# Swapping stationary and moving operand in the one-hot matmuls that build the expert lists

**Trace summary.** How to read it: one execution, slowest core, us unless ns; L and a number is a source line. 1 busy time by engine, 2 the same in 40 slices (tenths; PEclk the granted TensorE clock), 3 DMA queues, 4 the chain that set the end, 5 groups by cost and what they waited for, 6 DMA issues and landing times. The chain is left out here.

```text
span 5480.0 us, 99852 instructions
## 1 busy us (share of the span) xinstructions
PE 4749.5 (87%) x28132; PEld 3779.1 (69%) x28132; DVE 3895.5 (71%) x5271; ACT 3816.2 (70%) x7601; POOL 3515.0 (64%) x3015
## 2 busy tenths in 40 slices
PE   7888689998788789898898988988889888898987
PEld 5777467776676467667676676766767667676676
DVE  7777531011554689888888888888888788888887
ACT  4555032221112798898898899888889889888896
POOL 1112021100552488888798898987889889798898
PEclk9999769999899899999999999999999999999999
DMA  2111222221543122223232232322323223232232
GB/s 69 49 46 51 103 35 64 67 59 53 126 113 78 57 78 91 88 78 94 75 92 88 80 94 78 94 92 72 94 78 94 87 76 96 72 93 89 79 94 76
DMA packets 284947, 437.19 MB, mean 80 GB/s; under 512 B 36413, under 2 KB 130493, under 8 KB 283741
## 3 DMA queue, kind: packets, MB, share of 16 engines
q1 hardware_dynamic: 274397, 403.43, 24.2%
q0 software_dynamic: 9984, 27.28, 3.0%
HBM read 377.12 MB, written 53.48 MB: 79 GB/s over the span
## 5 line engine op out<-in xcount | busy, mean ns | idle before, releaser
L1847 POOL TENSOR_TENSOR mb_hC<-mb_h,mb_C 128x512 f32<-128x512 f32 x2048 | 2625.1, 1313 | 484.9 <-PE mb_ps_y L1594 450.6
L1976 ACT ACTIVATE mb_dA<-mb_delta,mb_A 128x512 f32<-128x512 f32 x1664 | 1175.9, 715 | 111.2 <-DVE mb_h L2139 107.5
L1594 PE MATMUL mb_ps_y<-mb_ident,mb_hC 128*128 128x128 f32 x8192 | 1239.8, 279 | 13.9 <-POOL mb_hC L1847 13.3
L1944 ACT ACTIVATE mb_X<-mb_duT,mb_Bt 128x256 f32<-128x256 f32 x2496 | 1161.7, 499 | 0.1
L1575 PE MATMUL mb_ps_d<-mb_ident,mb_X 128*128 128x128 f32 x4992 | 878.6, 287 | 294.6 <-DVE mb_h L2139 252.0
L1575 PEld LDWEIGHTS mb_ps_d<-mb_ident,mb_X 128*128 128x128 f32 x4992 | 614.7, 145 | 723.5 <-DVE mb_h L2139 454.6
L2139 DVE TENSOR_TENSOR_SCAN mb_h<-mb_dA,mb_hl,mb_ps_d 128x512 f32<-128x512 f32 x832 | 1021.7, 1264 | 95.4 <-PE mb_ps_d L1577 57.6
L2139 DVE TENSOR_TENSOR_SCAN mb_h<-mb_dA,mb_ps_d 128x512 f32<-128x512 f32 x832 | 974.5, 1204 | 117.6 <-PE mb_ps_d L1577 92.3
L1594 PEld LDWEIGHTS mb_ps_y<-mb_ident,mb_hC 128*128 128x128 f32 x8192 | 991.2, 145 | 54.9 <-issue 24.8
L1577 PE MATMUL mb_ps_d<-mb_diagB,mb_duT 128*128 128x128 f32 x3328 | 667.5, 284 | 0.0
L1577 PEld LDWEIGHTS mb_ps_d<-mb_diagB,mb_duT 128*128 128x128 f32 x3328 | 527.2, 200 | 0.0
(11 more groups left out here) (252 smaller groups left out, 7286.9 us busy)
## 6 DMA issues: line engine op xcount, KB each, us to landing
mb_C<-mb_BC_dram SPq DMA_DIRECT2D x1024, 256.0 KB, 3.2
ew_w<-in_L_ffn_w_dram SPq DMA_DIRECT2D x16, 1024.0 KB, 7.9
mb_B<-mb_BC_dram SPq DMA_DIRECT2D x48, 256.0 KB, 3.6
y_dram<-ex_o SPq DMA_DIRECT2D x72, 128.0 KB, 1.7
att_x<-in_x_dram SPq DMA_DIRECT2D x8, 1024.0 KB, 5.7
x_dram<-att_x SPq DMA_DIRECT2D x64, 128.0 KB, 1.7
xn_dram<-att_xn SPq DMA_DIRECT2D x64, 128.0 KB, 1.8
gr_x<-x_dram SPq DMA_DIRECT2D x8, 1024.0 KB, 7.9
```

Source lines behind the costliest of these rows:

```text
L1594: last = T_.matmul(ps_y[:, i, q * P:q * P + P], hC[:, m % RC, q * P:q * P + P], ident[:, :], is_transpose=True, start=False, stop=(s == NS ...
L1847: G(hC[:, m % RC, :], h[:, m % RH, :], Cb[:, s % NC, :], ALU.mult).then_inc(s_hc, 1)
L1944: S(X[:, (g * 2 * NZ + n) % RX, q, :], duT[:, turned(g, p), q, :], ACT.Copy, scale=Bt[:, hf, q, s:s + 1]).then_inc(s_xa, 1)
L1976: S(dA[:, m % RA, :], delta[:, g * NI + t, :], ACT.Exp, scale=A[:, g * NI + t, s:s + 1]).then_inc(s_da, 1)
```

**Old kernel.**

- time, median of 3: 5464.29 us (5464.2 to 5484.58)
- profiled execution, its time: 5481.89 us
- its span: 5480.0 us
- granted TensorE clock, mean: 0.936
- TensorE matmul / weight load busy: 4749.5 us (87%) / 3779.1 us (69%)
- VectorE / ScalarE / GpSimd busy: 3895.5 us (71%) / 3816.2 us (70%) / 3515.0 us (64%)

**Task.**

```python
probs = jax.nn.softmax(xf @ gate_w.T + gate_b, axis=-1)      # 8192 tokens x 8 experts
topw, topi = jax.lax.top_k(probs, TOPK)                      # TOPK = 2
...
sel_w, sel_idx = jax.lax.top_k(wm.T, cap)                    # cap = 1228 tokens of each expert
sel_w = jnp.maximum(sel_w, 0.0)
xg = xf[sel_idx]
h = jax.nn.gelu(jnp.einsum('ecd,edh->ech', xg, w1) + b1[:, None, :], approximate=False)
out = jnp.einsum('ech,ehd->ecd', h, w2) + b2[:, None, :]
...
of = jnp.zeros((T, D), x.dtype).at[sel_idx.reshape(-1)].add(weighted.reshape(-1, D))
```

**Patch.** The two operands of the 128 table matmuls change places. HI (80 columns) becomes the stationary operand and LO (128 columns) the moving one, so the sum is the table transposed, 80 x 128. It is gathered in a part of the bank that held `ps_te`, which VectorE has read by then. At the end VectorE copies it to SBUF, TensorE transposes it with the identity that GpSimd made for the experts phase, and VectorE copies the result to the integer table as before.

```diff
+        turned = m.sb("turned", [NH, P])
...
         ps_te = m.ps("te", [P, E * NT])
+        ps_n = ps_te[0:NH, 0:P]
...
                 for k in range(2):
                     for j in range(TC):
-                        last = T.matmul(ps_c[:, :], LO[:, c % 2, k, j, :], HI[:, c % 2, k, j, :], start=(c + k + j == 0),
+                        last = T.matmul(ps_n[:, :], HI[:, c % 2, k, j, :], LO[:, c % 2, k, j, :], start=(c + k + j == 0),
                                         stop=(c == NCK - 1 and k == 1 and j == TC - 1))
                 last.then_inc(s_mm, 1)
+            pe.wait_ge(s_num, 1)
+            pe.wait_ge(experts.s_id, 2)
+            T.transpose(ps_c[:, :], turned[:, :], experts.ident[0:NH, 0:NH]).then_inc(s_nt, 1)
...
             dve.wait_ge(s_mm, NCK)
+            V.tensor_copy(turned[:, :], ps_n[:, :]).then_inc(s_num, 1)
+            dve.wait_ge(s_nt, 1)
             V.tensor_copy(table[:, :], ps_c[:, :]).then_inc(s_tab, 1)
```

More of the change, by code:

```diff
@@ L660, in routing_phase @@
         ps_te = m.ps("te", [P, E * NT])
+        ps_n = ps_te[0:NH, 0:P]
         ps_ie = m.ps("ie", [P, E * NT])
-        (s_dve, s_act, s_iota, s_sub, s_cnt, s_tot, s_g, s_e, s_tg, s_ig, s_te, s_ie, s_lo, s_he, s_hi, s_mm, s_tab, s_rest, s_yr) = m.sems(
-            "dve act iota sub cnt tot g e tg ig te ie lo he hi mm tab rest yr")
+        (s_dve, s_act, s_iota, s_sub, s_cnt, s_tot, s_g, s_e, s_tg, s_ig, s_te, s_ie, s_lo, s_he, s_hi, s_mm, s_num, s_nt, s_tab, s_rest, s_yr) = m.sems(
+            "dve act iota sub cnt tot g e tg ig te ie lo he hi mm num nt tab rest yr")
         block = ctx.enter_context(nc.Block())
```

**Forecast.** It took TensorE's weight loads at the low clock to bound the table stage. 13 us less in the stage and about 1.2 us added at its end summed to minus 12, 5452 us; it put 5454, range 5441 to 5476.

**Outcome.** The kernel needs nearly the same time, 0.4% less.

| | before | after |
|---|---|---|
| time, median of 20 | 5470.27 us (5451.99 to 5508.0) | 5451.71 us (5425.56 to 5479.7) |
| ratio, 95% interval | | 0.996 (0.9943 to 0.9978) |
| profiled span | 5480.0 us | 5477.9 us |
| granted TensorE clock, mean | 0.936 | 0.937 |
| first product of the table stage to table written | 55.2 us | 38.3 us |

The kernel is a little faster: 0.4%, 22 us of 5470, with the interval from 12 to 31 us. The medians are 18.6 us apart. The two profiled executions are only 2.1 us apart, although the table stage alone is 16.9 us shorter; where the rest went is taken up under the experiments.

What follows compares the result with a forecast made beforehand.

Steps and rivals of the forecast that it cites:

- TensorE's weight loads set the pace before the change: Table stage before the change: loading 128 stationary columns, not moving 80, sets 211 ns an instruction at clock 0.50.
- the exchange alone gains nothing: Table stage at clock 0.50: 80 stationary and 128 moving columns should still take about 210 ns an instruction.
- the clock will rise once the products, not the loads, set the pace: Table stage: the array then streams nearly all the time, so the clock goes from 0.50 to 1.00.
- it rises some 10 us into the stage: Table stage: three chunks at 3.4 us before the clock rises, thirteen at 2.4 after, 41.4 us against 54.6.
- a chunk (16 instructions) then takes 2.4 us: Table stage at clock 1.00: 151 ns per 128-on-128 instruction, at most 2.4 us a chunk; VectorE and ScalarE allow about that.
- turning the result at the end adds 1.2 us: End of the table stage: one more copy of 0.24 us, a transpose and two handovers, about 1.2 us.
- what the stage gains lands whole in the time: Whole kernel: the change acts only in the table stage, so its minus 12 us gives 5452 us.
- the 2 us taken off it: Whole kernel: 5454 us was put down instead of the summed 5452, as executions differ by 20 us.

**Why the prediction was right, and which of its terms were off.**

The main cause, as measured: in the kernel before, the table's 128 float32 products waited for their 128-column weight loads and ran for all of their 55 us at a granted clock of 0.50 (1.2 GHz), a chunk in 3.4 us. With the operands exchanged, so that the longer one moves, the clock rose to 1.00 (2.4 GHz) about 5 us after the first product, a chunk took 2.22 us, and the stage 38.3 us: 16.9 us less. The whole kernel's ratio of 0.996 (0.9943 to 0.9978), 12 to 31 us of 5470, agrees with this.

- Step: TensorE's weight loads set the pace before the change, at 211 ns an instruction. Right. With the load cut to 80 columns and only 48 moving, at the same clock of 0.50, the pace was 136 ns, and it was 136 ns as well with 80 moving on 80 before the clock rose. That is 0.64 of 211; the loaded columns are 0.625. The Trainium skill, "TensorE: Matmul & The Clock Gate", section "LDWEIGHTS (loading the stationary operand)", has the load's time grow with the stationary columns; the runs agree in the proportion. Its formula would make 107 ns of 128 columns (an estimate from the page), while these loads came 211 ns apart at 0.50, so on the size the measurement decides.
- Step: at 0.50, 80 stationary and 128 moving columns cost as much as 128 and 80, so the exchange alone gains nothing. Right. From the first product to the release of the first chunk's buffer, which lets VectorE make the third chunk's one-hot array, took 3.78 us in both kernels (692.53 to 696.31 and 692.04 to 695.82), all at 0.50.
- Step: the clock will rise once the products, not the loads, set the pace. Right, and it is the main cause. With the operands in their old places and the moving one padded with zeros to 128 columns the clock rose too, the stage took 38.1 us and the kernel ran at 0.9974 (0.9952 to 0.9995) of before. Exchanging the operands was thus not needed for the gain. With the operands exchanged and only 80 columns moving on 80 (a part of the table is left out) the clock also rose, and the stage took 32.3 us, so the shorter load can give back the clock as well; with only 48 moving on 80 it stayed at 0.50 to the end. In these five shapes the clock rose where at least as many columns moved as were stationary, and not where fewer did; where between them it turns, and why, no run shows. The Trainium skill, same page, section "What's actually happening", says that the gate goes by how busy TensorE has been. In the profile of the kernel before, TensorE's matmuls and weight loads were both busy for 27.00 us of 27.00 and the clock stayed at 0.50; with 80 columns on 80 the matmuls were busy 2.84 us of 4.00 and it stayed at 1.00. So the busy time of the profile does not tell the clock, and here the measurement decides.
- Step: it rises some 10 us into the stage. Too late: the window from 696 to 700 us already averaged 0.84, 4 to 8 us after the first product at 692.0, and from 700 us it was 1.00.
- Step: a chunk (16 instructions) then takes 2.4 us, as 128-on-128 instructions take 151 ns. This term was mis-sized. The 151 ns were the busy time of a Mamba group over its count, a group whose work other engines feed. In the table stage, 32 instructions of 128 moving on 80 took 3.62 us, 113 ns each, and in the padded kernel 16 of 128 on 128 took 1.86 us, 116 ns each. The loop through VectorE, ScalarE and TensorE then gave 2.22 us a chunk. With the earlier rise this makes the stage's gain 16.9 us where 12 were forecast.
- Step: turning the result at the end adds 1.2 us. It added 0.67 us (729.41 to 730.08) before the same last copy.
- Step: what the stage gains lands whole in the time. The ratio agrees with it but is too wide to show it; the experts phase behind it took 612.5 us against 612.9. The clock did not carry over: it was back at 0.50 from 736 us on, while TensorE waited for gathered rows.

The predicted 5454 us is 2.3 us from the measured median of 5451.71, but that is in part luck: the medians of 3 and of 20 executions of the kernel before differ by 6 us. As a change the forecast was too small: the sum gave 12 us, 10 were put down (a ratio of 0.998), and the measured interval begins at 12. The sum was short for the reasons above, a rise put too late and a chunk put at 2.4 us; the 2 us taken off it had no reason but the scatter.

What stays open is whether the whole kernel gained anything beyond the stage's 16.9 us. The interval of 12 to 31 us is met by the stage alone, and the later phases, the same code in every kernel, scatter by more than the interval is wide: the Mamba phase by 53 us over six traces.

**What to carry to other kernels.**

Where small float32 matmuls have a longer stationary than moving operand, look at the granted clock of that stretch before counting columns: here the exchange cost nothing at 1.2 GHz and its gain was all in the clock. If turning the result is awkward, padding the moving operand may do the same; here it brought the stage from 55.2 to 38.1 us with more arithmetic, not less. A stationary operand no longer than the moving one gave back the clock too (80 on 80 columns, in a kernel that leaves out a part of the table). And read a small gain from the stage that the edit touches, since phases with the same code moved by 15 and 53 us between executions.

**What the runs showed of the hardware that was not expected.**

- At 1.00 the load of 128 against 80 stationary columns made 3 ns of difference (116 against 113 ns an instruction) when 128 columns moved behind it.
- Fewer columns could run at the lower clock and more at the higher: 48 moving columns on 80 took 136 ns each at 0.50, 128 on 128 took 116 ns at 1.00.
- With 80 on 80 columns at 1.00 TensorE was busy 2.84 us of 4, and VectorE's one-hot products filled all 4.00: the stage's next bound, at 32.3 us.
- The clock could also fall while TensorE never paused. Shortly before the table stage of the kernel before, at 650 us, one-column matmuls with 128-column loads begin, and the clock goes from 1.00 to 0.50 with TensorE busy all the time; an instruction then takes 200 ns. The windows (stretch, its length, busy time of matmuls, weight loads, VectorE, ScalarE and GpSimd with instructions, TensorE clock, DMA share, GB/s), the first still with other matmuls until 650 us:

```profile
648.00:652.00 4.00, 4.00 (x30) 3.77 (x28) 0.00 (x0) 0.60 (x1) 0.00 (x0) 1.00 0.00 0
652.00:656.00 4.00, 4.00 (x29) 4.00 (x28) 0.00 (x0) 0.00 (x0) 0.00 (x0) 0.74 0.00 0
656.00:660.00 4.00, 4.00 (x21) 4.00 (x20) 0.00 (x0) 0.00 (x0) 0.00 (x0) 0.50 0.00 0
660.00:664.00 4.00, 4.00 (x20) 4.00 (x21) 0.00 (x0) 0.00 (x0) 0.00 (x0) 0.50 0.00 0
```
